# Hybrid attention block: the first stage's six PSUM score banks divided four and two in place of three and three

## The edit

The ring of banks for the scores of the maxima has four banks and that for the scores of the exponentials two; each had three. TensorE may now write unit n of the maxima once unit n - 4 is reduced (it was n - 3), and slot n of the exponentials once slot n - 2 is read (it was n - 3). Order, shapes and number of instructions stay.

```diff
-MX_RING, ST_RING, P_RING, PT_RING = 3, 3, 8, 4
+MX_RING, ST_RING, P_RING, PT_RING = 4, 2, 8, 4
```

## The computation

```python
def attn_a(x):                                   # T=2048, C=128, H=16, D=8
    q = (x @ Wq + bq).reshape(B, T, H, D).transpose(0, 2, 1, 3)
    k = x @ Wk + bk
    v = x @ Wv + bv
    q = apply_rope(q); k = apply_rope(k)
    att = jnp.einsum('bhqd,bkd->bhqk', q, k) / jnp.sqrt(jnp.float32(D))
    att = jnp.where(causal[None, None], att, -jnp.inf)
    att = jax.nn.softmax(att, axis=-1)
    out = jnp.einsum('bhqk,bkd->bhqd', att, v).transpose(0, 2, 1, 3).reshape(B, T, C)
    return out @ Wo + bo

x = x + attn_a(layernorm(x))
x = x + ffn(layernorm(x))       # gated experts with an attention of their own
x = x + attn_b(layernorm(x))    # a gated scan
x = x + ffn(layernorm(x))
```

## The kernel as it stood

| | before |
|---|---|
| time, median of 3 runs | 1214.9 us |
| profiled execution, own time | 1215.51 us |
| span of the profiled execution | 1213.7 us |
| PE busy | 1059.7 us (87%) |
| DVE busy | 812.1 us (67%) |
| ACT busy | 625.0 us (51%) |
| POOL busy | 207.2 us (17%) |
| granted TensorE clock, mean | 0.952 |

### Its profile

One profiled execution on the slowest core, in us unless ns is written; L12 is line 12 of the kernel. 1 busy time (PEld: TensorE's weight loads), 2 busy tenths in 40 slices (PEclk: granted clock), 3 DMA queues, 4 the chain that ended last, 5 costly groups with the idle time before them and its releaser, 6 DMA issues.

```text
span 1213.7 us, 17415 instructions
## 1 busy us (share of the span) xinstructions
PE 1059.7 (87%) x5970; PEld 602.1 (50%) x5970; DVE 812.1 (67%) x2063; ACT 625.0 (51%) x1274; POOL 207.2 (17%) x302
## 2 busy tenths in 40 slices
PE   3888888888999988978999988898879899889996
PEld 2532232222222222326777765655556677667764
DVE  5677779989988887726666455665576766455443
ACT  1354456566788877862333256545424333255544
POOL 3022123511000000001000033413130000043333
PEclk9997789989999999988999989999989999999999
DMA  4000001100001000002333100010012233000000
GB/s 132 1 1 1 1 2 35 36 2 2 1 1 53 1 1 2 1 16 90 123 122 121 36 1 1 1 54 1 2 52 89 104 123 121 18 1 10 9 9 10
DMA packets 18232, 42.06 MB, mean 35 GB/s; under 512 B 3008, under 2 KB 7664, under 8 KB 18144
## 3 DMA queue, kind: packets, MB, share of 16 engines
q1 hardware_dynamic: 16160, 39.98, 9.8%
q10 hardware_dynamic: 1696, 0.56, 0.2%
q0 software_dynamic: 288, 0.41, 0.2%
HBM read 39.57 MB, written 1.31 MB: 34 GB/s over the span
## 4 chain that ended last, share of the span: by engine, by line
PE 64%; DVE 21%; ACT 8%; issue 5%; POOL 2%; DMA 0%; ACTq 0%; POOLq 0%; DVEq 0%
PE psum L1184 21%; PE psum L1064 10%; DVE m_part L1424 9%; PE psum L1262 6%; PE psum L1045 6%; PE psum L1016 5%; PE psum L1217 4%; PE psum L967 4%; PE psum L1252 3%; DVE fm L1645 2%; ACT o_sb L908 2%; ACT probs L783 2%; DVE xn L1339 1%; PE psum L1023 1%; DVE stats L1326 1%
## 5 line engine op out<-in xcount | busy, mean ns | idle before, releaser
L1424 DVE TENSOR_REDUCE m_part<-psum 128x1 f32<-128x384 f32 (+4 forms) x620 | 346.8, 617 | 68.3 <-PE psum L1016 51.7
L783 ACT ACTIVATE probs<-psum 128x512 f32<-128x512 f32 x544 | 293.7, 602 | 147.2 <-PE psum L1045 116.6
L1016 PE MATMUL psum<-kT,after_q 56*128 56x128 bf16 (+3 forms) x832 | 194.3, 330 | 28.6 <-DVE m_part L1424 24.3
L1045 PE MATMUL psum<-after_q,kT 59*128 59x512 bf16 x544 | 176.4, 403 | 19.2 <-ACT probs L783 17.5
L884 ACT ACTIVATE xs_halves<-after_a 128x512 fp32r<-128x512 f32 x128 | 80.9, 632 | 158.5 <-DVE after_a L1539 85.6
L1064 PE MATMUL psum<-probs,v_ones 128*32 128x512 f32 x1088 | 155.2, 645 | 0.0
L1262 PE MATMUL psum<-w_expert_o,aoT 128*128 128x512 f32 x384 | 122.4, 434 | 23.2 <-ACT after_q L924 8.6
L1548 DVE TENSOR_TENSOR xs_halves<-after_a,xs_halves 128x512 fp32r<-128x512 f32 x128 | 89.1, 696 | 72.5 <-ACT xs_halves L884 72.5
L1184 PE MATMUL psum<-xs_halves,w_expert_q 128*128 128x512 f32 x384 | 116.6, 413 | 21.1 <-ACT xs_halves L884 16.5
L1045 PEld LDWEIGHTS psum<-after_q,kT 59*128 59x128 bf16 x544 | 42.0, 95 | 158.3 <-ACT probs L783 110.8
L681 POOL TENSOR_TENSOR qkv<-o_sb,v_ones 128x512 f32<-128x512 f32 x32 | 41.1, 1285 | 449.8 <-ACT v_ones L908 449.8
(11 more groups left out here) (215 smaller groups left out, 1200.1 us busy)
## 6 DMA issues: line engine op xcount, KB each, us to landing
rb<-rw_rows SPq DMA_DIRECT2D x43, 512.0 KB, 3.6
turn<-rw_rows SPq DMA_DIRECT2D x21, 512.0 KB, 3.7
X<-in_L_attn_a_x_dram SPq DMA_DIRECT2D x4, 256.0 KB, 6.5
out_dram<-X SPq DMA_DIRECT2D x4, 256.0 KB, 2.3
rw_rows<-rwT ACTq DMA_DIRECT2D x8, 32.0 KB, 1.6
sq_junk<-in_L_attn_b_W_U_dram POOLq DMA_DIRECT2D x1, 128.0 KB, 3.4
w_v<-in_L_attn_b_W_V_dram POOLq DMA_DIRECT2D x1, 128.0 KB, 6.0
w_qkv<-in_L_attn_a_Wq_dram ACTq DMA_DIRECT2D x1, 64.0 KB, 2.9
```

What stands on the lines that cost most here:

```text
L783: act.activation(probs[:, n % P_RING, :], st_bank(n), ACT.Exp, scale=SCALE_A).then_inc(probs_ready, 1)
L1016: last = pe.matmul(mx_bank(n)[:, w * a:w * a + w], qT[lo:lo + QK_ROWS, AT[i] % Q_RING, P * (j0 + a):P * (j0 + a) + P], kT[lo:lo + QK_ROWS, ...
L1045: last = pe.matmul(st_bank(n), kT[lo:lo + ST_ROWS, P * j:P * j + P], qT[lo:lo + ST_ROWS, AT[i] % Q_RING, w * x:w * x + w], start=True, sto ...
L1424: dve.tensor_reduce(m_part[:, j0:j0 + nj, r, piece], mx_bank(n)[:, 0:nj * nk * P].rearrange("p (a b) -> p a b", a=nj), AX_X, ALU.max).then ...
```

## A guess before measuring

No engine alone sets the first stage's pace; TensorE's in-order waits for ScalarE and VectorE do. A loss of 14 us, less perhaps a tenth of 23.5 us, leaves +12 us: 1227 us, range 1211 to 1245.

## Measured

Change in run time: +1.3%.

With four and two banks the kernel took 1226.27 us (median of 4 runs, 1225.98 to 1229.71), beside 1214.66 us for the kernel before: 11.6 us more. The ratio over all runs is 1.0132, with a 95% interval of 1.0094 to 1.0170.

A forecast was written before the change was run, and what follows sets the result against it.

The forecast's parts named there:

- The loss: First stage, TensorE waiting for ScalarE's slots with two banks: 14 us, about half of 27 us over 136 key blocks.
- the gain: First stage, fourth bank for the maxima: gives back perhaps a tenth of TensorE's 23.5 us of waiting for VectorE.
- The main cause: Each key block: third and fourth scores wait for the first and second exponentials, weighing slips 0.2 us, ScalarE runs dry.
- a price of 0.2 us: One key block: fourth slot waits until 346.64, 0.2 us later than it was, and the weighing goes back as much.
- The halving: Over 136 key blocks: 27 us cut to 14, many blocks being spread over other work with ScalarE less loaded.
- the argument from one late block: First stage: fourth bank gives back little, VectorE's work not being less and TensorE now stopping at the slots instead.
- The rival: First stage: VectorE sets the pace, its 51.2 us of waits shrink a quarter, ScalarE absorbs; about 1202 us; faster 0.15.

## Afterwards

### Why the prediction was right, and where its sum was wrong

**The outcome.** Forecast were 1227 us, slower, in a range of 1211 to 1245; measured were 1226.27 us beside 1214.66, +11.6 us with +12 forecast. The total was met by luck: it is the difference of two terms, both far too small, whose errors nearly cancelled. The loss was put at 14 us and is 32 by the medians, the gain was put at 2.4 us and is 17.

In what follows a slot is one 128x512 tile of scores for the exponentials, of which the first stage has 544, four to a block, and a unit is one tile of scores for the maxima, which VectorE reads.

**The main cause.** With two banks for the scores of the exponentials, the third scores of a block of four have to wait for the first exponential and the fourth for the second. TensorE works in order, so the weighing of the values and the next block's first scores go back too, and ScalarE runs dry during the weighing. That was said in the prediction, and it is what the trace shows: first scores, 0.43 us, first exponential, 0.65, third scores, 0.49, fourth scores, 0.32, weighing, 0.99, next first scores, 2.88 us in all. None of the 60 blocks of slots 280 to 520 took less than 2.87 us, where with three banks the shortest took 2.39, the same loop without the 0.49; the median block went from 2.64 us to 2.93. TensorE's idle time for ScalarE's exponentials went from 17.5 us to 48.1. With the third bank taken away and not given to the maxima, the kernel took 1242.87 us beside 1210.6 us, and slots 280 to 344 took 49.1 us in place of 43.1, exactly as with four and two. With four and two banks only from slot 280 on it took 1231.67 us, 21 more than before.

**The loss was mis-sized.** The prediction read a price of 0.2 us from one late block, multiplied it by 136 blocks to 27 us, and took half, 14, since blocks spread over more other work would lose less, ScalarE being less loaded there. Taking the bank away alone cost 2.75%, 32 us by the medians; between the first exponential and the last it cost 27.6 us (536.0 against 508.4, one execution of each). Both steps failed.

- The price was too low for the late blocks. It has the second exponential free its bank 1.03 us behind the start of the first, half of the 2.06 that the four take. But each lasts 0.60 us and they overlap, and the fourth scores of a block start 1.14 us (0.65 and 0.49) behind the first exponential. In the block that was read this makes 0.32 us in place of 0.2. Slots 280 to 543 lost 21.4 us when the bank alone was taken away, some 66 blocks at 0.33, and 24.3 us with four and two.
- The halving was laid over the whole stage, and the loss isn't spread like that. With three and two banks the 70 blocks up to slot 280 lost 6.1 us, 0.09 each, and slots 168 to 220 only 0.7 us (44.3 against 43.6), where ScalarE has time to spare (busy 29.93 us of 43.60, against 35.80 of 43.10 in slots 280 to 344). More other work did not make a block lose less, either: in slots 168 to 520 of the kernel with four and two, blocks in which ScalarE also did a copy lost more, 0.30 us on average against 0.17 in those without. That one bank less bridges less of the copy would explain it and was not tested.

**The fourth bank was mis-sized more.** The prediction had it give back about a tenth of the 23.5 us that TensorE had waited for VectorE, 2.4 us, because VectorE's work is not made less. It gives back about 17 us (1.0275 without it, 1.0132 with it). The 23.5 us were the idle time of TensorE's matmuls alone; its weight loads for the units waited 85.5 us for VectorE in the same 60 to 540 us, and 32.1 with four and two. The step that failed is the argument from one late block, where the slots hold TensorE, to the whole stage. Two things lay outside that block:

- In slots 60 to 220 TensorE waits for VectorE. Its weight loads for the units waited 43.6 us for it before and 16.8 with four and two. In slots 168 to 220, at the full clock in both, VectorE was busy 39.76 us of 43.6 and sets the pace; with four and two they took 41.0 us, and that wait went from 14.6 us to 1.5. With three and two banks they took 44.3.
- In slots 24 to 60 the clock was at 1.2 GHz for 34.1 us before and for 14.0 with four and two, and the stretch took 9.5 us less. No row that the prediction used could have shown it.

**The rival.** The way to the other side, VectorE's waits shrinking while ScalarE's slack absorbs the lost bank, is in part what happens up to slot 280: from slot 24 to there VectorE's waits for the units fell from 25.9 us to 12.6. But 9.5 of the 14 us gained lie in slots 24 to 60 and go with the clock, of which that argument says nothing. With four and two banks in slots 24 to 279 alone the kernel took 1194.73 us beside 1209.17 us, 1.2% faster (ratio 0.9836 to 0.9922). The prediction treated it as an alternative for the whole stage; it holds in part up to slot 280, and the forecast behind it.

**What stays open.** Why TensorE's clock falls less in slots 24 to 60 with four banks was not settled. Nor is it known how much of the 6.8 us gained in slots 60 to 220 is the clock's: with three and three banks there and 10.2 us at 1.2 GHz in place of 20.5 (the kernel with four and two from slot 280 on) they took 155.7 us, beside 158.8 before and 152.0 with four and two. And the sum of the loop was read from timelines, not tested by shortening one of its terms, other than by the third bank, which takes the 0.49 out; the one attempt, moving a unit of maxima ahead of the fourth scores, gave 1222.89 us and changed nothing that can be told apart, because the unit had run beside the scores all along.

### What to carry to other kernels

When an engine that works in order feeds two readers from one pool of buffers, ask stretch by stretch which reader is the busier, and don't carry a price from one block to a stage whose limits shift: here the same division of six banks gained 12 us in the first half of the stage and cost 21 in the second. Since banks are only numbers in a program that is laid out in advance, the division can change in the middle: four and two up to slot 280, three and three behind it, took 1198.7 us beside 1210.6. To size a ring, add up the loop through it from a timeline (write, wait for the reader, and the other work that the writer does before it comes back) and set it beside the reader's own work: here 2.88 us with two banks and 2.39 with three, for four exponentials that run 2.16 and 2.06 us.

### What was not expected of the hardware

**The time of slots 24 to 60 went with the granted clock.** Its length times the granted clock lies between 40.9 and 43.3 us in all eight kernels, while the length goes from 48.6 to 59.4: 58.9 x 0.71 = 41.8 us before, 49.4 x 0.86 = 42.5 with four and two, and 42.5 again with the units moved, 59.4 x 0.71 = 42.2 with three and two. The mixed kernels give 51.1 x 0.80 = 40.9 (four and two up to slot 280), 57.6 x 0.73 = 42.0 (from slot 280), 58.8 x 0.72 = 42.3 (in slots 0 to 23), and 48.6 x 0.89 = 43.3 (in slots 24 to 279). The kernels with four banks for the maxima there were granted 0.80 to 0.89 of 2.4 GHz on average, those with three banks 0.71 to 0.73, each a mix of the levels 1.2 and 2.4 GHz. In the kernel before TensorE wasn't idle when the clock fell: in 84.2 to 143.1 us it was busy 52.93 us of 58.90. One trace of each kernel shows the clock, so this is a pattern over eight executions and not a shown cause.

**A drop of the clock can cost almost nothing, or little.** From the first exponential to slot 24 the kernel before ran without any drop and took 53.2 us; with four and two banks the clock was at 1.2 GHz for 23.6 us of that stretch, and it took 53.6. The other kernels show a price with three banks: the two mixed kernels that have three and three in these slots and had 27.3 us at 1.2 GHz took 55.2 and 55.3 us, 2 more than the kernel before. With four and two, 24.3 us at 1.2 GHz took 53.7 and 3.4 us took 53.3. Each is one execution.

**Scores and units of maxima on different halves of the rows share their time.** A unit between the fourth scores and the weighing left the distance between them at 0.32 us, the same as with no unit there.
